# Layer-norm statistics by groups of four heads, a second room for odd tiles, and the third tile turned one part later

### What does this kernel compute?

```python
# x, ctx: (16, 256, 512) fp32; w_gate, w_up: (2048, 512); w_down: (512, 2048)
def _layernorm(x, eps=1e-05):                      # over the last axis, no scale or shift
    m, v = jnp.mean(x, -1, keepdims=True), jnp.var(x, -1, keepdims=True)
    return (x - m) / jnp.sqrt(v + eps)

def attention(q, k, v):                            # 16 heads of 32, one chunk of 256 keys, causal
    scores = jnp.einsum('bhqd,bhkd->bhqk', q, k) * 32 ** -0.5
    scores = jnp.where(k_off > q_idx, -inf, scores)
    return softmax(scores) @ v

x = x + attention(_layernorm(x), ctx, ctx)
y = _layernorm(x)
x = x + (silu(y @ w_gate.T) * (y @ w_up.T)) @ w_down.T
```

### Which lines change?

The statistics of y are no longer taken over 512 columns of a tile when the tile is complete. After each group of four heads, two instructions take them over that group's 128 columns, one for each of the batch's two tiles, and the moments are then aggregated over the four groups. For the last group of a step they come right behind VectorE's own addition, for the others two ticks or more after the group's last head. The constant is added to the variance by an instruction with two tensor inputs (the larger of variance plus constant, and variance) in place of one with a single tensor input. Odd tiles of y are normed into another room: `v_rest`, or in the first step the second half of `h_full`; a norm waits for the turning of the tile two before it, and the uses of that room get waits in turn. For the second batch of a step, the moments, the norm of the fourth tile and, in the first step, its split come one part earlier, and the third tile is turned one part later.

```diff
--- before.py
+++ after.py
@@ -77,13 +77,12 @@
 VALUES_3 = {(t + 2, 0): which for (t, _), which in VALUES_1.items()}
 
 
-Tail = namedtuple("Tail", "stats moments norm turned split")
-TAIL = Tail({(21, 0): (0,), (21, 1): (1,), (34, 1): (2,), (34, 2): (3,)}, {(22, 0): 0, (34, 2): 1},
-            {(30, 1): 0, (32, 1): 1, (35, 0): 2, (35, 2): 3}, {(31, 0): 0, (33, 0): 1, (35, 2): 2, (36, 1): 3},
+Tail = namedtuple("Tail", "moments norm turned split")
+TAIL = Tail({(22, 0): 0, (34, 1): 1},
+            {(30, 1): 0, (32, 1): 1, (35, 0): 2, (35, 1): 3}, {(31, 0): 0, (33, 0): 1, (36, 0): 2, (36, 1): 3},
             {(36, 2): 0, (37, 0): 1, (37, 1): 2, (37, 2): 3})
 TAIL_SECOND = TAIL._replace(split={(34, 1): 0, (35, 0): 1, (36, 0): 2, (36, 1): 3})
-TAIL_FIRST = Tail({(34, 1): (2, 3)}, {(34, 1): 1}, {(34, 2): 2, (35, 0): 3}, {(35, 0): 2, (35, 1): 3},
-                  {(35, 0): 2, (35, 2): 3})
+TAIL_FIRST = Tail({(34, 1): 1}, {(34, 2): 2, (35, 0): 3}, {(35, 0): 2, (35, 1): 3}, {(35, 0): 2, (35, 1): 3})
 
 
 def tail(step):
@@ -207,7 +206,7 @@
         quotient = sb("quotient", [P, 2, 2, 4])
         y_in = sb("y_in", [P, dim])
         neg_max = sb("neg_max", [P, 2, 2])
-        in_stats, y_stats = sb("in_stats", [P, 2, 6]), sb("y_stats", [P, 2, 6])
+        in_stats, y_stats = sb("in_stats", [P, 2, 6]), sb("y_stats", [P, 2, 4, 6])
         in_moments, y_moments = sb("in_moments", [P, 2, 2]), sb("y_moments", [P, T_PAIR, 2])
         in_var, y_var = sb("in_var", [P, 2]), sb("y_var", [P, T_PAIR])
         in_rstd, y_rstd = sb("in_rstd", [P, 2]), sb("y_rstd", [P, T_PAIR])
@@ -351,6 +350,12 @@
 
             before = (t, part - 1) if part else (t - 1, 2)
             return [a for kind, a, _ in ends[step.fed].get(before, []) if kind == "gate"]
+
+        def y_buffer(step, tile):
+
+            if tile % 2 == 0:
+                return y_in[:]
+            return h_full[:, 1] if step is FIRST else v_rest[:].rearrange("p t h d -> p (t h d)")
 
         def y_bank(tile, step):
 
@@ -721,7 +726,7 @@
                     pe.wait_ge(turn_lo_done, fills(i, 3 if step is LAST_HEADS else FILLS) + 1)
                 for k in range(kd):
                     mm = pe.transpose(y_bank(tile, step)[:, k * P:(k + 1) * P],
-                                      y_in[:, k * P:(k + 1) * P], ident[:])
+                                      y_buffer(step, tile)[:, k * P:(k + 1) * P], ident[:])
                 mm.then_inc(y_turned, 1)
 
             def product(i, n, step):
@@ -850,30 +855,39 @@
                     dve.tensor_scalar(x_in[:, tile, :], x_in[:, tile, :], in_moments[:, tile, 0:1],
                                       in_rstd[:, tile:tile + 1], ALU.subtract, ALU.mult).then_inc(in_normed, 1)
 
-            def y_stats_of(i, tile):
-
-                if tile % 2 == 0:
-
-                    dve.wait_ge(x_att_added, fills(i, 2 * tile + 4))
-                dve.bn_stats(y_stats[:, tile % 2, :], attended(i)[:, tile, :]).then_inc(y_stats_done, 1)
+            def y_stats_of(i, g):
+
+                dve.wait_ge(x_att_added, fills(i, g) + 1)
+                for n in range(2):
+                    dve.bn_stats(y_stats[:, n, g % 4, :], attended(i)[:, 2 * (g // 4) + n, (g % 4) * P:(g % 4 + 1) * P]
+                                 ).then_inc(y_stats_done, 1)
 
             def y_moments_of(i, half):
 
-                dve.wait_ge(y_stats_done, tokens(i, 2 * half) + 2)
+                dve.wait_ge(y_stats_done, 2 * fills(i, 4 * half + 4))
                 dve.sem_inc(dve_passed, 1)
                 for tile in range(2):
-                    dve.bn_aggr(y_moments[:, 2 * half + tile, :], y_stats[:, tile, :]).then_inc(y_moments_done, 1)
+                    dve.bn_aggr(y_moments[:, 2 * half + tile, :],
+                                y_stats[:, tile].rearrange("p c s -> p (c s)")).then_inc(y_moments_done, 1)
                 dve.wait_ge(y_moments_done, tokens(i, 2 * half) + 2)
-                dve.tensor_scalar(y_var[:, 2 * half:2 * half + 2], y_moments[:, 2 * half:2 * half + 2, 1],
-                                  EPS, None, ALU.add).then_inc(y_var_done, 1)
+                var = y_moments[:, 2 * half:2 * half + 2, 1]
+                dve.scalar_tensor_tensor(out=y_var[:, 2 * half:2 * half + 2], in0=var, scalar=EPS, in1=var,
+                                         op0=ALU.add, op1=ALU.max).then_inc(y_var_done, 1)
 
             def y_norm(i, tile, step):
                 if tile % 2 == 0:
                     dve.wait_ge(y_rstd_done, batch(i, tile // 2) + 1)
-                if tile != step.y_tiles[0]:
-
-                    dve.wait_ge(y_turned, tokens(i, tile))
-                dve.tensor_scalar(y_in[:], attended(i)[:, tile, :], y_moments[:, tile, 0:1],
+                elif step is FIRST:
+
+                    dve.wait_ge(w_hi_done[0], pieces // 2)
+                    dve.wait_ge(w_hi_done[1], pieces // 2)
+                if tile >= 2 and tile - 2 in step.y_tiles:
+
+                    dve.wait_ge(y_turned, tokens(i, tile - 1))
+                if tile == 1:
+
+                    dve.wait_ge(v_ready, 2 * batch(i, 2) + 1 if step.batches == 2 else 2 * batch(i, 0) + 2)
+                dve.tensor_scalar(y_buffer(step, tile), attended(i)[:, tile, :], y_moments[:, tile, 0:1],
                                   y_rstd[:, tile:tile + 1], ALU.subtract, ALU.mult).then_inc(y_normed, 1)
 
             def mask_scores(i, t, step):
@@ -933,6 +947,7 @@
                 dve.reciprocal(quotient[:, n % 2], heads_out[:, n % 2, :, :, HD]).then_inc(quotient_done, 1)
                 if ends_batch_last(step, g):
                     add_heads(dve, i, g)
+                    y_stats_of(i, g)
 
             def gated(i, j, step):
 
@@ -977,9 +992,8 @@
                     input_moments(i, INPUT_MOMENTS[t, part])
                 if INPUT_NORM.get((t, part), 3) <= step.batches:
                     input_norm(i, INPUT_NORM[t, part])
-                for tile in tail(step).stats.get((t, part), ()):
-                    if tile in step.y_tiles:
-                        y_stats_of(i, tile)
+                if part == 2 and t % 4 == 0 and t - 8 in step.heads and not ends_batch_last(step, t // 4 - 2):
+                    y_stats_of(i, t // 4 - 2)
                 if 2 * tail(step).moments.get((t, part), T_PAIR) in step.y_tiles:
                     y_moments_of(i, tail(step).moments[t, part])
                 if tail(step).norm.get((t, part)) in step.y_tiles:
@@ -1186,6 +1200,9 @@
 
                 h = slice(8 * half, 8 * half + 8)
                 pool.wait_ge(v1_done, 2 * batch(i, b) + half + 1)
+                if i > 1 and b == 0:
+
+                    pool.wait_ge(y_turned, tokens(i - 1, 3) + 1)
                 if not none(2 * batch(i, b) + half):
 
                     pool.wait_ge(v_ready, 2 * batch(i, b) + half)
```

### What does the profiler show before the change?

One profiled execution on the slowest core, in us unless ns is written; L12 is line 12 of the kernel. 1 busy time (PEld: TensorE's weight loads), 2 busy tenths in 40 slices (PEclk: granted clock), 3 DMA queues, 4 the chain that ended last, 5 costly groups with the idle time before them and its releaser, 6 DMA issues.

```text
span 1365.8 us, 23420 instructions
## 1 busy us (share of the span) xinstructions
PE 1308.3 (96%) x7678; PEld 1064.9 (78%) x7678; DVE 897.5 (66%) x2482; ACT 583.6 (43%) x1229; POOL 415.2 (30%) x397
## 2 busy tenths in 40 slices
PE   6598889999999999999999999999999999999998
PEld 3388777878788877888778877788788877778898
DVE  5666766777676766777667776777667675653433
ACT  6545435443444434554255434454245443431111
POOL 4458642233223322233123322232222331211111
PEclk9789999999999999999999999999999999999999
DMA  8688869787696957978497766879488784842353
GB/s 305 205 265 284 276 210 226 178 188 171 177 210 169 218 136 191 222 165 210 138 237 176 189 159 184 219 159 220 130 217 201 169 221 129 192 131 93 111 201 136
DMA packets 271574, 260.05 MB, mean 190 GB/s; under 512 B 183264, under 2 KB 213984, under 8 KB 271456
## 3 DMA queue, kind: packets, MB, share of 16 engines
q1 hardware_dynamic: 243040, 222.37, 62.2%
q10 hardware_dynamic: 28416, 36.20, 9.7%
HBM read 149.42 MB, written 20.97 MB: 125 GB/s over the span
## 4 chain that ended last, share of the span: by engine, by line
PE 86%; DVE 5%; POOL 2%; issue 2%; DMA 2%; ACTq 2%; ACT 2%; DVEq 0%; POOLq 0%; SPq 0%
PE gate_ps L775 25%; PE up_ps L775 24%; PE down_ps L754 24%; PE pv_ps L709 5%; PE score_ps L680 4%; PE turn_ps L650 2%; ACTq L424 1%; DMA x_in<-x_dram 1%; DVE x_pairs L960 1%; DMA stacks<-split 1%; PE pt_ps L691 1%; DVE y_in L876 1%; ACT probs L1040 1%; POOL gu_lo L1210 1%; PE up_ps L754 0%
## 5 line engine op out<-in xcount | busy, mean ns | idle before, releaser
L1203 POOL TENSOR_TENSOR h_lo<-h_full,h_hi 128x512 fp32r<-128x512 f32 (+1 forms) x144 | 170.4, 1183 | 518.8 <-ACT h_hi L1116 518.8
L1040 ACT ACTIVATE probs<-probs,neg_max 128x128 f32<-128x128 f32 (+1 forms) x512 | 208.7, 449 | 189.4 <-DVE neg_max L891 183.6
L1116 ACT ACTIVATE h_hi<-h_full 128x512 fp32r<-128x512 f32 (+1 forms) x144 | 84.2, 585 | 342.3 <-DVE h_full L950 338.2
L960 DVE TENSOR_TENSOR x_pairs<-x_pairs,down_ps 128x512 f32<-128x512 f32 x249 | 170.1, 684 | 83.2 <-PE down_ps L754 82.6
L775 PE MATMUL gate_ps<-yt_hi,gu_hi 128*128 128x512 f32 (+1 forms) x576 | 215.9, 375 | 8.3 <-DVE h_full L942 6.0
L775 PE MATMUL gate_ps<-yt_hi,gu_lo 128*128 128x512 f32 (+1 forms) x576 | 219.0, 380 | 0.0
L775 PE MATMUL up_ps<-yt_hi,gu_lo 128*128 128x512 f32 (+1 forms) x576 | 218.9, 380 | 0.0
L775 PE MATMUL gate_ps<-yt_lo,gu_hi 128*128 128x512 f32 (+1 forms) x576 | 213.1, 370 | 0.0
L775 PE MATMUL up_ps<-yt_hi,gu_hi 128*128 128x512 f32 (+1 forms) x576 | 212.9, 370 | 0.0
L775 PE MATMUL up_ps<-yt_lo,gu_hi 128*128 128x512 f32 (+1 forms) x576 | 212.3, 368 | 0.0
L891 DVE CUSTOM_DVE_ANT_0 probs<-score_ps,mask 128x128 f32<-128x128 f32 x480 | 152.1, 354 | 80.3 <-PE score_ps L680 78.7
(11 more groups left out here) (105 smaller groups left out, 1977.1 us busy)
## 6 DMA issues: line engine op xcount, KB each, us to landing
gu_lo<-gu_lo_dram SPq DMA_DIRECT2D x128, 512.0 KB, 4.6
dn_lo<-dn_lo_dram SPq DMA_DIRECT2D x64, 512.0 KB, 4.0
stacks<-split SPq DMA_DIRECT2D x360, 64.0 KB, 2.5
stacks<-split ACTq DMA_DIRECT2D x360, 64.0 KB, 3.1
x_in<-x_dram SPq DMA_DIRECT2D x16, 512.0 KB, 4.7
ctx_in<-ctx_dram SPq DMA_DIRECT2D x16, 512.0 KB, 5.8
gu_lo_dram<-gu_lo SPq DMA_DIRECT2D x16, 512.0 KB, 5.2
out_dram<-x_pairs SPq DMA_DIRECT2D x32, 256.0 KB, 4.4
```

The lines of the kernel that those rows point to most:

```text
L960: dve.tensor_tensor(x, x, down_bank(k, tile, step)[:], ALU.add).then_inc(down_free, 1)
L1040: act.activation(p, p, ACT.Exp, bias=neg_max[:, t % 2, tile:tile + 1], scale=-1.0).then_inc(exp_done, 1)
L1116: act.activation(h_hi[:, j % per, columns(step)], h_full[:, j % 2, columns(step)], ACT.Copy).then_inc(h_hi_done, 1)
L1203: pool.tensor_tensor(h_lo[:, j % per, columns(step)], h_full[:, j % 2, columns(step)], h_hi[:, j % per, columns(step)].bitcast(F32), ALU.s ...
```

### What were the times without the change?

| | before |
|---|---|
| time, median of 3 (lowest to highest) | 1367.64 us (1366.69 to 1371.48) |
| the profiled execution: its own time, its span | 1367.81 us, 1365.8 us |
| TensorE matmul busy | 1308.3 us, 96% |
| VectorE busy | 897.5 us, 66% |
| ScalarE busy | 583.6 us, 43% |
| GpSimd busy | 415.2 us, 30% |
| mean granted clock of TensorE | 0.986 |

### Did it help?

Change in run time: -0.77%.

The changed kernel takes 1358.15 us (median of 5 runs, 1354.68 to 1360.59) against 1367.64 us (5 runs, 1366.34 to 1374.11): ratio 0.9923, 95% interval 0.9898 to 0.9948, or about 10 us less. The profiled execution took 1358.15 us, with a span of 1356.1 us where the one before had 1365.8 us: 9.7 us less.

A forecast was written before the change was run, and what follows sets the result against it. The prediction took TensorE to bound the six middle pairs, busy 157.1 of 158.6 us. Its terms, 5.6 + 2 + 1.5 - 1 = 8.1 us saved, gave 1359.5 us, range 1355.5 to 1364.5 us.

The forecast's parts named there:

- The middle pairs: At the ends of the six middle pairs, all six TensorE waits for the third tile's norm gone, 5.6 us saved.
- The small statistics: VectorE's sixteen small instructions for 4 large: 0.2 to 0.3 us each, no cost in middle pairs, perhaps 1 us in first batch.
- The first batch: TensorE's waits for the first two norms: shorter statistics, second norm not waiting for the first turn, together about 2 us saved.
- The second step: Constant added to the variance took 2.42 us, TensorE idle 1.68 us; two-input form may be held less, 1.5 us saved.

### Why was the prediction right?

**The main cause, shown.** The time fell from 1367.64 to 1358.15 us chiefly because TensorE stopped waiting, at the end of each of the six middle pairs, for the norm of the third tile of y: 0.94 us each before, none after. The stretch of TensorE's timeline around the turns of the third and fourth tile took 7.57 us before and 6.38 us after. VectorE's reciprocals, 64 in each trace, tell where the time went: between the 13th, in the first middle pair, and the 61st, in the step behind the sixth, the changed kernel gained 6.6 us. With the statistics by groups alone the stretch took 6.57 us and the kernel 1360.80 us; with whole statistics but the later turn and the second room, 6.60 us and 1361.84 us. Either part ends the wait, so their gains do not add: together they give 6.38 us. With neither, the second room left alone, the kernel took 1366.88 us and all six waits were back.

**The middle pairs (forecast: 5.6 us saved; 6.6 us measured).** The mechanism was right, the size short. The forecast took the idle time that the profile names, 0.94 us a pair. But a product takes 0.39 us from start to end and the next one starts 0.23 us behind it; an idle counted from one product's end leaves out the 0.16 us by which the next would have overlapped it. Before, the turn at 504.60 us started 1.33 us behind the start of the product ahead, and the product behind it 0.41 us later:

```profile
503.27 0.39 PE L775 MATMUL gate_ps<-yt_hi,gu_hi 128*128 128x512 f32 x1
...
505.01 0.48 PE L775 MATMUL gate_ps<-yt_lo,gu_hi 128*128 128x512 f32 x1
```

After, these distances are 0.24 and 0.35 us (500.57 to 500.81 to 501.16). That is 1.09 and 0.06 us, most of the stretch's 1.19 us. Of these 7.1 us in six pairs, 0.5 us were given back elsewhere in the pairs; where was not looked into.

**The later turn and the second room.** The forecast did not weigh them apart and had the later turn among the reasons for the middle gain. Alone, the later turn made the kernel slower: 1371.04 us. It cleared the third tile's wait and put one of 0.90 us in front of the fourth tile's turn, whose norm had to wait for the single room and then behind a gated product of 0.69 us. The middle pairs lost 1.4 us by it in the profiled execution and the second step's end, where the same order stands, 2.2 us; the other 1.4 us of the 5.0 us between the spans had arisen before the edit first acts. The second room is worth something in the middle only beside the later turn; and the two, once the statistics are by groups, add 0.2 us a pair.

**The small statistics (forecast: 0.2 to 0.3 us each, no cost in the middle, perhaps 1 us in the first batch).** They took 0.28 us each where the whole ones took 0.69 us, by their records 4.5 us a pair for 2.8 us. Records of neighbours overlap, though: as busy time all 128 took 30.7 us, the 32 whole ones 21.9 us. This was on VectorE, which had room. The 1 us in the first batch is not seen: TensorE's waits for `pt` are 13.2 us before, 13.3 us after, and 14.3 to 16.9 us in the five other kernels, with either kind of statistics. At the fourth reciprocal two kernels whose programs are the same up to there stand at 62.35 and 65.67 us, so an effect of this size cannot be read from one trace each.

**The first batch (forecast: 2 us, from shorter statistics and from the second norm no longer waiting for the first turn, 0.95 us).** The first turn came 0.66 us sooner (68.19 for 68.85 us) and its wait shrank from 5.50 to 4.91 us, but the second wait stayed at 0.95 us. This is the first step of the argument that failed. The freed norm started soon, at 68.52 us, and then took 2.10 us, because GpSimd was subtracting the low part of a weight until 70.34 us. The timeline of the changed kernel:

```profile
67.81 2.53 POOL L1233 TENSOR_TENSOR dn_lo<-dn_raw,dn_hi 128x1024 fp32r<-128x1024 f32 x1
...
68.52 2.10 DVE L890 TENSOR_SCALAR h_full<-x_pairs,y_moments,y_rstd 128x512 f32<-128x512 f32 x1
...
70.68 1.11 PE L728 MATMUL down_ps<-ident,h_full 128*128 128x128 f32 x4 [0.95 <-DVE h_full L890]
```

Before, this norm started only at 70.00 us, and it too ended 0.28 us behind the end of that subtraction (71.28 and 71.00 us; after, 70.62 and 70.34 us). So GpSimd's instruction, not the single room, set the time of the second turn. The earlier split of this tile, which the forecast did not price, does show. From the fourth reciprocal to the first gate product it was 12.06 us before and 10.48 us after, 11.38 us with the statistics by groups alone, and 11.01 and 11.13 us in the two kernels with the second room and its earlier split but whole statistics: about 0.7 us for the statistics, 1 us for the split, 1.6 us together. How much of it lasts cannot be read. The lead was 3.5 us at the fifth reciprocal and 1.2 us at 187 us, late in the second step; but the kernel with the later turn alone, whose program is that of the kernel before up to there, was 1.4 us behind it at that place.

**The second step (forecast: 1.5 us from a constant that GpSimd holds up less).** The size was near, the reason wrong. With two tensor inputs the instruction still took 2.14 us in the changed kernel and ended with GpSimd's subtraction:

```profile
140.40 2.39 POOL L1227 TENSOR_TENSOR gu_lo<-gu_raw,gu_hi 128x1024 fp32r<-128x1024 f32 x1
140.67 2.14 DVE L874 SCALAR_TENSOR_TENSOR y_var<-y_moments 128x2 f32<-128x2 f32 x1
```

TensorE's wait behind it was 1.61 us, for 1.68 us before. The form does not decide: with the second room alone the two-input form took 0.16 us, and with the later turn alone the one-input form took 0.17 us. In both kernels it started in the same hundredth of a microsecond as GpSimd's instruction; but so it did in the kernel with whole statistics, the room and the later turn, where it took 2.41 us. Even where it was not held nothing lasted: these two kernels stood 3.1 and 0.6 us ahead of the one before at 145 us, and 0.6 us ahead and 1.5 us behind at 158 us.

The step's lasting gain, from 1.24 to 3.10 us ahead, arises at its end. TensorE's wait for the high part of h was 3.66 us before and 2.09 us after. VectorE's gated product no longer stands behind one whole statistic, nor its hidden product behind a second one and a norm for which VectorE idled 0.81 us until GpSimd's power was done; the hidden product ended 5.72 us behind the 12th reciprocal before and 4.16 us after. Before:

```profile
188.30 0.69 DVE L858 BATCH_NORM_STATS2 y_stats<-x_pairs 128x6 f32<-128x512 f32 x1
...
191.92 0.55 DVE L876 TENSOR_SCALAR y_in<-x_pairs,y_moments,y_rstd 128x512 f32<-128x512 f32 x1 [0.81 <-POOL y_rstd L1183]
192.38 0.41 DVE L950 SCALAR_TENSOR_TENSOR h_full<-h_full,up_ps 128x256 f32<-128x256 f32 x1
...
193.30 0.54 PE L754 MATMUL down_ps<-dn_hi,h_hi 128*128 128x512 f32 x1 [3.66 <-ACT h_hi L1116]
```

After:

```profile
187.06 0.49 DVE L862 BATCH_NORM_STATS2 y_stats<-x_pairs 128x6 f32<-128x128 f32 x2
...
189.57 0.42 DVE L965 SCALAR_TENSOR_TENSOR h_full<-h_full,up_ps 128x256 f32<-128x256 f32 x1
...
190.49 0.50 PE L759 MATMUL down_ps<-dn_hi,h_hi 128*128 128x512 f32 x1 [2.09 <-ACT h_hi L1130]
```

The other kernels bear this out: this wait was 2.1 us in all with statistics by groups and 3.6 or 3.7 us in all with whole ones. From the 12th to the 13th reciprocal the former gained 1.4 to 2.8 us on the kernel before, and the latter lost 0.4 to 2.2 us.

**The sum.** Forecast were 8.1 us, measured 9.5 us between the medians and 9.7 us between the spans. The middle was 1.0 us better than forecast. The first two steps gave 3.1 us at the first middle pair, where 2.5 us (2 + 1.5 - 1) had been forecast: of the two gains one came in part and in another way, the other had a wrong reason, the cost was not seen, and the gain at the second step's end was missing. That this part of the sum came near is luck.

### What carries over to other kernels?

A wait that comes back at every stage's end is priced best by the distance between the starts of the instructions around it, not by the idle time that is named, and it must be followed one tile on: moving a reader later while its source has a single buffer handed the wait to the next tile and cost time. Two remedies for one wait do not add up; of the parts of this change, the statistics by groups, with the moments one part earlier, had 6.8 of the 9.5 us alone. Gains in a start-up stage with other waits behind it should be counted at the first steady stage, not where they arise.

### What did the runs show of the hardware?

A VectorE instruction can stand still for the length of a GpSimd instruction. A norm of 128x512 that took 0.54 us undisturbed took 1.31 us beside GpSimd's subtraction at a middle pair (in both kernels) and 2.10 us in the first batch; the constant added to 128x2 values, 0.16 or 0.17 us undisturbed, took 2.14 and 2.42 us. In the changed kernel at a middle pair:

```profile
487.20 1.30 POOL L1220 TENSOR_TENSOR h_lo<-h_full,h_hi 128x512 fp32r<-128x512 f32 x1 [4.38 <-ACT h_hi L1130]
487.47 1.31 DVE L890 TENSOR_SCALAR v_rest<-x_pairs,y_moments,y_rstd 128x512 f32<-128x512 f32 x1
```

The Trainium skill, "SBUF — State Buffer", section "Who interferes with whom", says that a VectorE instruction in a two-port mode contends with GpSimd, that one with two inputs in SBUF contends with a GpSimd instruction that reads SBUF, and that in the two-port modes whoever issues first holds the shared ports for its whole instruction. The traces agree that VectorE's instruction is held to the end of GpSimd's: the two-input constant, begun 0.27 us behind GpSimd's subtraction, ended within 0.02 us of it, and the single-input form within 0.03 us (145.02 and 144.99 us). The held norms ended 0.28 us behind GpSimd's instruction, at the middle pair (488.78 and 488.50 us) as in the first batch; as they take 0.54 us undisturbed, not all of their time fell behind its end. Which instruction was first in the cases that started in the same hundredth of a microsecond, the rows do not show.

A statistic of 128 columns took 0.28 us and one of 512 columns 0.69 us; as busy time the four pieces of a tile took 0.96 us (30.7 us for 32 tiles) and the whole 0.68 us (21.9 us for 32), so splitting cost 0.09 us for each further piece. The Trainium skill, "Perfetto Trace Analysis", section "Optimizing Scalar/DVE Operations", says that where such an engine is not saturated but makes others wait, breaking up instructions can let work finish sooner. Here the trace agrees: VectorE, at 66% of the span, took on 6.6 us and the kernel became about 9.5 us shorter.
